# One block kernel: gathered rows of the later lists transposed by DMA instead of TensorE, the last post-processing regrouped, some start-up work moved

## The edit

Four edits. (1) For lists 2 to 7 TensorE no longer transposes: ScalarE converts all gathered rows to float16 in one operation at chunk 11 of the list before, VectorE makes the low part in another, and the sync engine's queue issues 8 DMA transposes of 128x512 float16, 4 for each part, 128 KB each. The first product of the next list waits for all 8. Lists 0 and 1 stay as they were. (2) GpSimd runs the whole post-processing of the second last group ahead of storing the second list's tokens, and gathers the second list's rows behind the first half of the last group's; VectorE's statistics for both move from chunks 5 and 9 to 0 and 5 of list 0. (3) `update_parts(0)` moves from chunk 0 of list 1 to chunk 15 of list 0. (4) At the start the modulation weights of the later rows (4 x 1024 KB) are issued by ScalarE behind its first evacuation instead of by the sync engine, and ScalarE makes two high parts of the first values that VectorE made.

```diff
+        rows_hi, rows_lo = (x2[i][:]....bitcast(F16).rearrange("p (k n) -> p k n", k=KT) for i in range(2))
-        KEPT_FROM = (FC - CC, FC - CC - 1)
+        KEPT_FROM = FC - CC
+        FIRST_BY_DMA = 2
+        ROWS_AT = 11
# sync engine
-            for cc in range(CC):
-                sp.dma_start(wb_stage[cc], w_mod[cc * P:(cc + 1) * P, 2 * D:6 * D]).then_inc(s_wb[cc], 16)
+            def transpose_rows(n):
+                sp.wait_ge(rows_hi_done, n - 1)
+                sp.wait_ge(ff1_pe, nth(n - 1, FC, 0))
+                for a, half in enumerate((rows_hi, rows_lo)):
+                    if a == 1:
+                        sp.wait_ge(rows_lo_done, n - 1)
+                    for kt in range(KT):
+                        sp.dma_start_transpose(fT16[n % 2][a][:, :, kt * P:(kt + 1) * P], half[:, kt, :]).then_inc(s_ft, 16)
+            sp.wait_ge(post_done, NG)
+            store_rows(NG - 2, (NG - 2) % 2)
             load_kept(1)
             load_weights(7)
             for n in ORDER:
                 if n == 0:
-                    sp.wait_ge(post_done, NG)
-                    store_rows(NG - 2, (NG - 2) % 2)
...
+                if n >= 1 and n + 1 < B:
+                    transpose_rows(n + 1)
# TensorE
-                    if f == 0 and t % 3 == 0:
+                    if f == 0 and t % 3 == 0 and n < FIRST_BY_DMA:
                         pe.wait_ge(ft_lo, nth(n, CC, cc + 1))
+                    if f == 0 and t == 0 and n >= FIRST_BY_DMA:
+                        pe.wait_ge(s_ft, 16 * 2 * KT * (n - 1))
...
-                    if n + 1 < B and 0 <= cc < CC:
+                    if n == 0 and 0 <= cc < CC:
...
                         transpose_kept(n + 1, cc, aux[cc % 2])
# ScalarE, start
+            for cc in range(CC):
+                act.dma_start(wb_stage[cc], w_mod[cc * P:(cc + 1) * P, 2 * D:6 * D]).then_inc(s_wb[cc], 16)
...
+            for kk in range(2, 4):
+                act.wait_ge(kv_evac, kk + 1)
+                act.wait_ge(v_hi, kk - 1)
+                nc.scalar.activation(v16[:, 0, (kk - 2) * D:(kk - 1) * D], first32[kk - 1], ACT.Identity).then_inc(v_hi, 1)
# ScalarE, lists (at chunk ROWS_AT of list n, for n + 1)
+            def rows_high(n):
+                act.wait_ge(s_gh[n % 2], 16 * KT * (n // 2 + 1))
...
+                nc.scalar.activation(rows_hi, hs[n % 2], ACT.Identity).then_inc(rows_hi_done, 1)
# VectorE, lists
+            def rows_low(n):
+                dve.wait_ge(rows_hi_done, n - 1)
...
+                nc.vector.tensor_tensor(rows_lo, hs[n % 2], rows_hi, ALU.subtract).then_inc(rows_lo_done, 1)
...
-                        if f == 5:
+                        if f == 0:
                             (statistics of group LAST, GB - 1)
-                        if f == 9:
+                        if f == 5:
                             (statistics of group B, 0)
...
-                    if n and f == (FC - 1 if n + 1 < B else TB):
+                    if f == (FC - 1 if n + 1 < B else TB):
                         update_parts(n)
-                    if n == 1 and f == 0:
-                        update_parts(0)
# GpSimd
-            wait_alone(r.s_slot, 2)
-            store_kept(nc, r, sel_rows, range(TB))
             normed_before(LAST, GB - 1)
             h_times(LAST, GB - 1)
             h_plus(LAST, GB - 1)
-            gather_h(1, h_rows[0:2 * T])
             base_times(LAST, GB - 1)
             base_plus(LAST, GB - 1)
+            wait_alone(r.s_slot, 2)
+            store_kept(nc, r, sel_rows, range(TB))
             normed_before(B, 0)
             h_times(B, 0)
             h_plus(B, 0)
+            gather_h(1, h_rows[0:2 * T])
             base_times(B, 0)
             base_plus(B, 0)
             gather_base(1, out_rows[0:2 * T])
```

More of the change, by code:

```diff
@@ L242, in block_phases @@
         gb_b2 = sb("gb_b2", [P, D], F32)
+        rows_hi, rows_lo = (x2[i][:].rearrange("p s n -> p (s n)").bitcast(F16).rearrange("p (k n) -> p k n", k=KT) for i in range(2))
         y = [hbuf[:].rearrange("p a b n -> p (a b) n"), base[:].rearrange("p a b n -> p (a b) n")]
@@ L262, in block_phases @@
         ft_lo = sem("ft_lo")
+        rows_hi_done = sem("rows_hi_done")
+        rows_lo_done = sem("rows_lo_done")
+        s_ft = sem("s_ft")
         ff1_pe = sem("ff1_pe")
@@ L807, in _ @@
                         ff2_of(n - 1, FC - 2 + f)
-                    cc = f - KEPT_FROM[n > 0]
-                    if n + 1 < B and 0 <= cc < CC:
-                        if n == 0 and cc == 1:
+                    cc = f - KEPT_FROM
+                    if n == 0 and 0 <= cc < CC:
+                        if cc == 1:
                             pe.wait_ge(acc_free, 2 * NG + 1)
@@ L948, in _ @@
             act.wait_ge(s_b, 16)
+            def rows_high(n):
+                act.wait_ge(s_gh[n % 2], 16 * KT * (n // 2 + 1))
+                if n == FIRST_BY_DMA:
+                    act.wait_ge(post_done, NG + 1)
+                else:
+                    act.wait_ge(s_ft, 16 * 2 * KT * (n - 2))
+                nc.scalar.activation(rows_hi, hs[n % 2], ACT.Identity).then_inc(rows_hi_done, 1)
             HIGH_AT = {2: 3, 4: 4, 6: 5, 7: 6, 9: 7}
@@ L964, in _ @@
                         nc.scalar.activation(r.e_neg[:, LAST * TB:], scores[:, AHEAD + LAST * TB:], ACT.Exp, scale=-1.0).then_inc(s_exps, 1)
-                    cc = f - KEPT_FROM[n > 0]
-                    if n + 1 < B and 0 <= cc < CC:
+                    cc = f - KEPT_FROM
+                    if n == 0 and 0 <= cc < CC:
                         kept_high(n + 1, cc, aux[cc % 2])
+                    if n >= 1 and n + 1 < B and f == ROWS_AT:
+                        rows_high(n + 1)
         @block.vector
@@ L1057, in first_piece, with first_low @@
                                                op0=ALU.mult, op1=ALU.add).then_inc(kv_evac, 1)
-                dve.wait_ge(kv_evac, kk + 1)
-                nc.vector.tensor_copy(dst[:, 0], raw).then_inc(v_hi, 1)
+                if kk == 1:
+                    dve.wait_ge(kv_evac, kk + 1)
+                    nc.vector.tensor_copy(dst[:, 0], raw).then_inc(v_hi, 1)
+            def first_low(kk):
+                dst = (k16, v16)[kk // 2][:, :, (kk % 2) * D:(kk % 2 + 1) * D]
                 dve.wait_ge(v_hi, kk)
-                nc.vector.tensor_tensor(dst[:, 1], raw, dst[:, 0], ALU.subtract).then_inc(first_split, 1)
+                nc.vector.tensor_tensor(dst[:, 1], first32[kk - 1], dst[:, 0], ALU.subtract).then_inc(first_split, 1)
             dve.wait_ge(s_bias, 2)
             first_piece(1)
+            first_low(1)
             dve.wait_ge(s_wsplit, 5)
@@ L1070, in _ @@
             first_piece(3)
+            first_low(2)
+            first_low(3)
             dve.wait_ge(first_split, 3)
@@ L1168, in kept_low @@
                 nc.vector.tensor_tensor(fT16[n % 2][1][:, cc, :], src, fT16[n % 2][0][:, cc, :], ALU.subtract).then_inc(ft_lo, 1)
+            def rows_low(n):
+                dve.wait_ge(rows_hi_done, n - 1)
+                if n > FIRST_BY_DMA:
+                    dve.wait_ge(s_ft, 16 * 2 * KT * (n - 2))
+                nc.vector.tensor_tensor(rows_lo, hs[n % 2], rows_hi, ALU.subtract).then_inc(rows_lo_done, 1)
             def rank_first(n):
@@ L1331, in _ @@
                             numbers(n + 1)
-                    cc = f - KEPT_FROM[n > 0]
-                    if n + 1 < B and 0 <= cc < CC:
+                    cc = f - KEPT_FROM
+                    if n == 0 and 0 <= cc < CC:
                         kept_low(n + 1, cc, aux[cc % 2])
-                    if n and f == (FC - 1 if n + 1 < B else TB):
+                    if n >= 1 and n + 1 < B and f == ROWS_AT:
+                        rows_low(n + 1)
+                    if f == (FC - 1 if n + 1 < B else TB):
                         update_parts(n)
-                    if n == 1 and f == 0:
-                        update_parts(0)
             for kt in range(KT):
```

## The computation

```python
x = L0_attn_x                                   # (8, 1024, 512) float32
mod = (silu(c) @ wmod).reshape(8, 6, 1, -1)     # sa, ca, ga, sb, cb, gb
ga, gb = (clamped away from zero, at least 0.25 in size)
h = layernorm(x) * (1 + ca) + sa
x = x + ga * attn(h, Wq, bq, Wk, bk, Wv, bv, temperature)   # 16 heads, softmax(k v^T * temperature), times q
h = layernorm(x) * (1 + cb) + sb
# ffn: per batch element
top_scores, top_idx = top_k(h @ w_router, 512)
sel = h[top_idx]
processed = gelu(sel @ W1 + b1) @ W2 + b2       # 512 -> 2048 -> 512
h[top_idx] += sigmoid(top_scores) * processed
x = x + gb * h
```

## Baseline

| | before |
|---|---|
| median of 3 runs (lowest, highest) | 2307.62 us (2303.21, 2310.8) |
| profiled execution: its own time, span of its profile | 2308.37 us, 2306.6 us |
| TensorE busy | 2249.3 us, 98% |
| VectorE busy | 1901.7 us, 82% |
| ScalarE busy | 1485.1 us, 64% |
| GpSimd busy | 1244.2 us, 54% |
| 1700 to 1720 us: TensorE busy, granted clock | 12.21 us, 0.74 |
| 1720 to 2180 us: TensorE busy in every stretch | all of it, granted clock 1.00 |
| 30 to 50 us: TensorE busy, DMA share, granted clock | 13.90 us, 0.82, 0.83 |
| `probs<-in_L_wmod` x4, 1024 KB each, issue to landing | 13.5 us |
| one 128x2048 conversion to float16 on ScalarE, on VectorE | 1.9 us, 2.3 us |

### Its profile

How to read it: one execution, slowest core, us unless ns; L and a number is a source line. 1 busy time by engine, 2 the same in 40 slices (tenths; PEclk the granted TensorE clock), 3 DMA queues, 4 the chain that set the end, 5 groups by cost and what they waited for, 6 DMA issues and landing times.

```text
span 2306.6 us, 35648 instructions
## 1 busy us (share of the span) xinstructions
PE 2249.3 (98%) x12746; PEld 879.7 (38%) x12746; DVE 1901.7 (82%) x2912; ACT 1485.1 (64%) x2621; POOL 1244.2 (54%) x1114
## 2 busy tenths in 40 slices
PE   7999999999999999999999999997989999999998
PEld 3333333333333333333333333331434444444443
DVE  6999999999999999999999999998863563563543
ACT  3888888888888888888888888888211111111110
POOL 5667766676666777666776667761542312302300
PEclk9999999999999999999999999999999999999999
DMA  7333343333333333333333333343331111201200
GB/s 242 85 78 79 77 107 74 79 92 73 83 97 74 74 78 94 86 71 90 78 75 91 83 74 85 77 86 105 116 87 51 53 35 51 67 21 51 60 19 19
DMA packets 121266, 179.81 MB, mean 78 GB/s; under 512 B 43736, under 2 KB 43736, under 8 KB 120576
## 3 DMA queue, kind: packets, MB, share of 16 engines
q1 hardware_dynamic: 111152, 152.03, 26.9%
q0 software_dynamic: 9728, 25.23, 3.6%
q10 hardware_dynamic: 208, 0.28, 0.1%
HBM read 67.18 MB, written 43.16 MB: 48 GB/s over the span
## 4 chain that ended last, share of the span: by engine, by line
PE 77%; DVE 13%; POOL 3%; ACT 3%; issue 2%; DMA 1%; SPq 0%; ACTq 0%; POOLq 0%; DVEq 0%
PE acc L641 17%; PE sc L592 17%; PE sc L795 13%; PE sc L782 12%; PE pj L604 10%; DVE nmax L1079 8%; PE pj L616 6%; ACT probs L863 2%; PE sc L627 1%; POOL x L1427 1%; DVE qn L1131 1%; DVE stats L1113 1%; ACT room L841 1%; DMA out<-base 1%; POOL hbuf L1436 0%
## 5 line engine op out<-in xcount | busy, mean ns | idle before, releaser
L863 ACT ACTIVATE probs<-sc,nmax 128x1024 f32<-128x1024 f32 x1024 | 1138.6, 1117 | 205.8 <-DVE nmax L1079 195.4
L1079 DVE TENSOR_REDUCE nmax<-sc 128x1 f32<-128x1024 f32 x1024 | 1214.6, 1214 | 41.5 <-PE sc L592 38.5
L641 PE MATMUL acc<-probs,qn 128*32 128x512 f32 x4096 | 545.8, 605 | 3.4 <-DVE x L1108 1.9
L958 ACT ACTIVATE probs<-sc,b_col 128x512 f32<-128x512 f32 x128 | 87.9, 687 | 485.0 <-PE sc L782 436.7
L604 PE MATMUL pj<-room 128*128 128x512 f16 x1500 | 385.2, 379 | 2.6 <-POOL room L1413 2.4
L795 PE MATMUL sc<-room,probs 128*128 128x512 f16 x1536 | 354.6, 381 | 8.4 <-DVE hbuf L1274 7.8
L592 PE MATMUL sc<-room 128*128 128x512 f16 x1024 | 308.2, 383 | 11.8 <-DMA room<-room 5.7
L592 PE MATMUL sc<-stacks 128*128 128x512 f16 x1024 | 308.4, 383 | 9.2 <-ACT probs L863 8.9
L1290 DVE CAST probs<-probs 128x512 f16<-128x512 f32 x128 | 62.6, 489 | 247.9 <-ACT probs L958 202.1
L795 PEld LDWEIGHTS sc<-room,probs 128*128 128x128 f16 x1536 | 150.7, 98 | 191.7 <-DVE probs L1292 8.3
L604 PEld LDWEIGHTS pj<-room 128*128 128x128 f16 x1500 | 146.1, 98 | 182.1 <-ACT room L834 7.6
(11 more groups left out here) (166 smaller groups left out, 2233.8 us busy)
## 6 DMA issues: line engine op xcount, KB each, us to landing
stacks<-room SPq DMA_DIRECT2D x512, 64.0 KB, 2.0
room<-room SPq DMA_DIRECT2D x508, 64.0 KB, 2.0
h_rows<-hbuf SPq DMA_DIRECT2D x132, 128.0 KB
out<-base SPq DMA_DIRECT2D x132, 128.0 KB
room<-in_L_attn_x SPq DMA_DIRECT2D x96, 128.0 KB, 2.8
rows<-mod_rows SPq DMA_DIRECT2D x32, 256.0 KB, 4.3
room<-in_L_ffn_W SPq DMA_DIRECT2D x8, 1024.0 KB, 5.2
probs<-in_L_wmod SPq DMA_DIRECT2D x4, 1024.0 KB, 13.5
```

Source lines behind the costliest of these rows:

```text
L641: mm = nc.tensor.matmul(acc[at:at + DH, :], qn[:, (p // 2) % 2, p % 2, h2, :], probs[:, (2 * p + h2) % PROBS, half * D:(half + 1) * D], st ...
L863: nc.scalar.activation(probs[:, u % PROBS, :], slot(g, ring_at(p, h2)), ACT.Exp, bias=nmax[:, u % PROBS:u % PROBS + 1], accum_out=rsum[:, ...
L958: nc.scalar.activation(g32[:, f % 2, :], ff[f % 2], ACT.Gelu_apprx_tanh, bias=b1_col[:, f:f + 1], scale=1.0 / WS).then_inc(gelu_done, 1)
L1079: nc.vector.tensor_reduce(nmax[:, u % PROBS:u % PROBS + 1], slot(g, ring_at(p, h2)), AX.X, ALU.max, negate=True).then_inc(max_done, 1)
```

## Timing with the edit

The edit hardly moved the run time (-0.35%).

The changed kernel took 2298.41 us (median of 9 runs, 2296.69 to 2301.64) against 2307.62 us before (also nine runs, 2303.21 to 2310.8). The ratio is 0.9965, 95% interval 0.9954 to 0.9975: 9.2 us faster, where 22 us were forecast; the time lies at the slow end of the forecast's range. The two profiled executions differ by 7.7 us (spans 2306.6 and 2298.9 us).

The account below looks back on a forecast made before the run. The prediction took TensorE to bound the second phase, busy in every stretch at full clock from 1720 to 2180 us. Sum: 2307.6 - 10.6 - 10.5 - 1 = 2285.5 us; predicted 2286 us, range 2276 to 2303.

Parts of the forecast that it names:

- transposes that leave TensorE: Second phase, six lists: four transposes per column block cost 0.44 us, 1.76 us a list; losing them gains 10.6 us.
- the 18 us that it left for the transfers: After chunk 11's evacuation and two conversions of about 2 us each, roughly 18 us remain for eight transfers, 1 MB.
- The forecast's way to the slow side: DMA transposes of 5 us served in turn: TensorE stands about 22 us before six lists, kernel near 2418 us; slower 0.14.
- the second term: Behind list 0: TensorE's 7.8 us wait and the next product's 5.28 instead of 2.59 us vanish; whole 10.5 us counted.
- the last output stores some 12 us forward: Moving half of GpSimd's post-processing ahead of the second list's tokens brings last stores forward, before list 0's chunk 15 needs them.
- The start: First stack copies, awaited 5.7 us by TensorE, no longer queue behind 4 MB of modulation weights; 1 us gained.

## Looking back

### Why the prediction was right or wrong

The prediction was 2285.5 us as a sum of three gains: 10.6 us for transposes that leave TensorE, 10.5 us for a stall behind list 0, 1 us at the start. The measured time was 2298.4 us against 2307.6, a gain of 9.2 us: the direction was right, the size less than half.

**What made the kernel faster is the DMA transposes.** TensorE paid 1.75 us a list for sixteen transposes, and in the trace after the change each of the six lists is 1.75 us shorter: 10.5 us in all, the term as forecast. The eight DMA transposes of a list are issued in 10.4 us, land 2.5 us after issue in the median, and are done some 9 us before TensorE asks; with everything but these and the start-up edit undone the kernel still took 2298.1 us, and with the start-up edit undone 2298.2 us. No run took the transposes away alone. The forecast put chunk 11 at 60 us of a list of 83 us, where the trace before has 57 of 84.6; the 18 us that it left for the transfers were there all the same (the conversions end at 1851.0 us, the next list's first product starts at 1869.3). The forecast's way to the slow side, transposes of 5 us served in turn, did not come. By the Trainium skill (DMA: Bandwidth & Descriptors, section on DMA Transpose) a plain DMA transpose takes 2-byte types and is issued only from the sync engine's or ScalarE's queue; the rows' first conversion to float16 agrees with that, and no run here tries another type or queue.

**The step that failed** is the second term. The forecast placed half of GpSimd's last post-processing in the 19.7 us in which GpSimd waited to store the second list's tokens, expected the last output stores some 12 us forward by it, and counted the whole stall behind list 0, with the slow products after it, as 10.5 us gained. It put the cost of that move at nothing. The stall did disappear: the wait of 7.8 us and the slow products are gone, and the shift between the traces falls by 10.5 us at that place. But the stores came forward only against list 0, which itself ran 13.6 us late by then: they were issued from 1687.3 us instead of 1688.7, since GpSimd's work ahead of them waits for VectorE's counting, and that ended 12.3 us later (the tokens are stored from 1649.4 us instead of 1637.1). With the GpSimd operations shrunk they were issued from 1679.7 us, 9.0 us forward. GpSimd's idle time was counted as free, and it was not. The post-processing now runs beside VectorE's densest stretch, and list 0 loses 10.2 us there. GpSimd's 128x1024 operations hold VectorE up: a cast of 0.43 us took 2.59 us, a subtraction of 0.69 us took 2.71 us, and a 128x2048 operation of 2.3 us took 4.4 us. With those four GpSimd operations shrunk to one column in 512, and nothing else touched, the three were back at 0.43, 0.69 and 2.28 us and the kernel took 2291.5 us: 6.9 us of the missing gain. The other 3.2 us of list 0 stay in that kernel: a wait of 2.1 us for VectorE (0.65 us before) and 1.7 us of low clock behind it. The trace puts them down to the statistics moved to the first chunk, which take 1.9 us ahead of VectorE's counting; no run took these away alone. With the four operations at full size but started behind VectorE's counting the slow VectorE operations moved with them, and the kernel took 2302.9 us. With the whole regrouping undone (GpSimd's order, the place of VectorE's statistics, the earlier update) it took 2298.1 us, within the scatter the same as with it, so the regrouping gained and lost the same amount.

TensorE's two long waits in list 0 of the changed kernel also cost clock. It had stood 3.46 and 2.96 us, the granted clock over the next 4.6 and 4.3 us was 0.63 and 0.61, a mean nearer to the lower level (1.2 GHz, 0.5) than to the upper (2.4 GHz, 1.0), and twelve products took 4.4 us instead of 2.75: 3.3 us of the 10.2. The forecast priced this for the stall it removed and not for a stall it might make.

The Trainium skill (SBUF — State Buffer, section Who interferes with whom, and the section on the two separate sides) says that GpSimd shares a pair of memory ports with VectorE, that the pair is held for a whole instruction, and that a VectorE instruction with two SBUF inputs then waits, while one with a single input does so only in certain modes, which copies and casts can enter. The traces agree that GpSimd and VectorE hold each other up, and for the two kinds of counting operations: beside GpSimd's work the one with a single input kept its 1.00 us, and the one with two took 1.11 us instead of 0.35. They agree on the length too: the cast began 0.03 us behind the first of two GpSimd operations of 2.4 us each and ended about 0.2 us after it. That the cast and the small copy, which have one input each, ran in such a mode is not shown by any run here; that they were held up is.

The same collisions had been in the kernel before: at 1655 us a cast of 1.76 us and a subtraction of 2.72 us beside GpSimd's `hbuf` operations. They cost TensorE nothing: no wait of it follows there until 1692 us, and VectorE had waited 0.9 to 1.4 us for its input ahead of them. The new place has no such idle time. The profile's GpSimd, idle for 19.7 us there, looked free; a row of idle time does not show what work placed in it does to a neighbour.

**The start** was counted as 1 us gained. In the traces the first groups came 0.7 to 1.8 us later in four executions that have the edit, and 0.6 us earlier with the edit undone. The last stack copies stand on ScalarE's queue behind the 4 MB of weights moved there, as forecast; these four took 6.1 us to land instead of 5.1 (median), and TensorE waited 6.0 to 7.0 us for the first copies instead of 5.7 us. But with the start-up edit undone alone the kernel took 2298.2 us, the same time. So the sign of this term was wrong in the traces, and its size is too small for the medians. Another 1.8 us in the changed kernel's trace, in the last group, came with a drop of the granted clock. The kernel with GpSimd's four operations behind the counting has the same instructions up to there and does not show it, but the ones with these operations shrunk and with the start-up edit undone do (1.8 and 1.6 us). Whether it belongs to the change stays open.

### What to carry to other kernels

Before filling an engine's idle time, look at what its neighbour does in that stretch. GpSimd operations on large tensors held up VectorE's casts and two-input operations by up to their own length, and that is free only where VectorE has idle time between its deadlines; a stretch where VectorE runs back to back under TensorE is the worst place for them. A ledger of shifts, the start of the same repeated instruction in both traces subtracted, separates gains and losses that cancel in the total: here a gain of 10.5 us and a loss of 10.2 us looked like an edit without effect.

### What the hardware showed that was not expected

A 128x512 VectorE cast took 0.43 us alone and 2.59 us beside a GpSimd operation on 128x1024 float32, a copy of 8 columns 1.48 us instead of 0.16, and GpSimd's own operation (2.4 us alone) took 4.28 us where VectorE's 128x2048 operation was already running: the hold-up goes both ways. Eight DMA transposes of 128x512 float16 needed 10.4 us of issue, about 1.3 us each, where a plain transfer's issue took 0.4 us on the same queue.
